# Another order of the matmuls in a feed, another order of the query loads, and a prologue in which the first maxima pass and the second group's projection alternate

## The diff under test

- `FEED` sets the order in a feed: it was unit, score eight times; it is five such pairs, then score, unit three times.
- In a block the queries' low part (`low_queries`) is sent right behind the high part; before, the DMA of the maxima's rows came between them on SyncE. That DMA is now issued by ScalarE behind its own copy, and TensorE transposes the maxima ahead of the last chunk's sums instead of behind them.
- The loads of the next stage's inputs (`next_stage`) are issued at other places in SyncE's order.
- In the prologue the ternary transposes come ahead of the second group's projection, and the 64 units of the first maxima pass alternate with it: in each quarter keys, 8 units, values, 8 units. The projection has banks of its own (`ps_z`, `ps_o`), and the second block's queries come behind the second quarter.

```diff
--- before.py
+++ after.py
@@ -40,6 +40,7 @@
 UP = UNITS // NP
 QUARTER_PAIR = 2
 VALUE_BANK = NMB - 1
+FEED = "msmsmsmsmssmsmsm"
 LATE_SUMS = NKC - 4
 NT = L // P
 LN1, LN2, LN3 = range(3)
@@ -324,7 +325,6 @@
 
                 for t in range(NQB):
                     keys_quarter(stage, b, s, t)
-                next_stage(stage, b, s)
 
             def next_stage(stage, b, s):
                 for t in range(2):
@@ -348,12 +348,6 @@
             def next_queries(b, k):
                 load_x(xq[:], batch_of(b, k + 1), (k + 1) % NQB).then_inc(xq_ld, 16)
                 load_w(wq[:], 0, (k + 1) // NQB % NG).then_inc(wq_ld, 16)
-
-            def maxima(f, k):
-
-                sp.wait_ge(mcp, f + 1)
-                both = qst[k % 2][RM0:RM0 + 2].rearrange("p h (q x) -> p (h q) x", x=P)
-                sp.dma_start(both.bitcast(F32), mrow[:].bitcast(F32)).then_inc(q_cur, 16)
 
             def store_context(n, i, stage):
                 wait_alone(sp, cbias, n + 2, passed)
@@ -418,8 +412,6 @@
                             store(bb, s - AGE[LN3])
                         if not last and 0 < s - KEY_STEP <= NQB:
                             keys_quarter(bb * NG + NG + 1, bb, NG + 1, s - KEY_STEP - 1)
-                if not last:
-                    next_stage(b * NG + NG + 1, b, NG + 1)
 
             sp.dma_start(rows[0:1, 8:10, :], band.rearrange("a (b n) -> a b n", b=2)).then_inc(band_ld, 16)
             sp.dma_start(bias[:], bqkv).then_inc(bias_ld, 16)
@@ -435,6 +427,7 @@
             for k in range(NST):
                 sp.sem_inc(c_st[k], 16)
             keys(0, 0, 0)
+            next_stage(0, 0, 0)
             sp.wait_ge(stk_ones, 4)
             sp.wait_ge(mask_ok, 2)
             for par in range(2):
@@ -444,11 +437,12 @@
             queries(0, 0)
             low_queries(0, 0)
             next_queries(0, 0)
-            keys(1, 0, 1)
-            queries(1, 1)
-            low_queries(1, 1)
+            for t in range(NQB):
+                keys_quarter(1, 0, 1, t)
+                if t == 1:
+                    queries(1, 1)
+                    low_queries(1, 1)
             next_queries(0, 1)
-            maxima(0, 0)
 
             def batch(b, last):
                 for i in range(NBLK):
@@ -457,6 +451,8 @@
                         if not (last and i >= NBLK - 2):
                             wait_alone(sp, qproj, n + 3, passed)
                             next_queries((n >> 4) & (NB - 1), i + 2)
+                        if i == 0:
+                            next_stage((n >> 2) + 1, (n >> 4) & (NB - 1), 1)
                         if projects(i, last):
                             block_quarter((n >> 2) + 1, (n >> 4) & (NB - 1), s + 1, i % NQB)
                         if i == NBLK - 1:
@@ -466,9 +462,6 @@
                         wait_alone(sp, sc, (n + 1) * (HG * NKC), passed)
                         if not (last and i >= NBLK - 2):
                             queries(n + 2, i + 2)
-                        if not (last and i == NBLK - 1):
-                            maxima(n + 1, i + 1)
-                        if not (last and i >= NBLK - 2):
                             low_queries(n + 2, i + 2)
                         if i == NBLK - 1:
                             load_second_tile((n >> 4) & (NB - 1), last)
@@ -566,14 +559,18 @@
 
             def feed(n, i, p, last):
 
-                for c in (2 * p, 2 * p + 1):
-                    for h in range(HG):
-                        u = HG * c + h
+                k, u = UP * p, UP * p
+                for what in FEED:
+                    if what == "s":
+                        c, h = divmod(k, HG)
+                        score(n, i, c, h, head=i == 0 and c == 0)
+                        k += 1
+                    else:
                         if projects(i, last) and p == QUARTER_PAIR + 1 and u < UP * p + NMB and u % NMB == VALUE_BANK:
                             pe.wait_ge(v_cp, (n >> 2) * NQB + (NQB + i % NQB + 1))
                         if not (last and i == NBLK - 1):
                             unit(u, n + 1, i + 1, (n >> 2) + 1 if i % NQB == NQB - 1 else None)
-                        score(n, i, c, h, head=i == 0 and c == 0)
+                        u += 1
 
             def context(n, i, p):
 
@@ -616,10 +613,10 @@
                         pe.wait_ge(mred, (n + 1) * UNITS + UP * (p + 1))
                         values_of(i % NQB, ps_m[:, VALUE_BANK, :])
                 for c in pe_sums(i):
+                    if c == NKC - 1 and not (last and i == NBLK - 1):
+                        maxima_to_rows(n + 1)
                     if c >= LATE_SUMS:
                         chunk_sums(n, i, c)
-                if not (last and i == NBLK - 1):
-                    maxima_to_rows(n + 1)
                 pe.wait_ge(padd, added(n, i) + additions(i))
                 column_sums(acc, False, True).then_inc(zdone, 1)
                 context(n, i, NP - 2)
@@ -716,16 +713,29 @@
             pe.sem_inc(zdone, 1)
             keys(0)
             queries(0, ps_m[:, 0, :])
-            keys(1, 1)
-            queries(1, ps_m[:, 0, :])
             ternary()
             pe.wait_ge(had_ld, 16)
             pe.wait_ge(mask_ld, 2 * HG * 16)
             pe.wait_ge(tern_c, 5)
+            pe.wait_ge(q_lo, 1)
+            pe.wait_ge(wkv_ld, 64)
+            for t in range(NQB):
+                if t > 0:
+                    pe.wait_ge(k_lo, NQB + t)
+                keys_of(1, t, ps_z[:, :])
+                for u in range(UNITS // NQB * t, UNITS // NQB * t + UNITS // NQB // 2):
+                    unit(u, 0, 0, 0)
+                if t > 0:
+                    pe.wait_ge(v_cp, NQB + t)
+                values_of(t, ps_o[:, :])
+                for u in range(UNITS // NQB * t + UNITS // NQB // 2, UNITS // NQB * (t + 1)):
+                    unit(u, 0, 0, 0)
+                if t == 1:
+                    queries(1, ps_s[:, 0, :])
+            pe.wait_ge(k_lo, 2 * NQB)
+            pe.wait_ge(v_cp, 2 * NQB)
+            maxima_to_rows(0, first=True)
             pe.wait_ge(q_lo, 2)
-            for u in range(UNITS):
-                unit(u, 0, 0, 0)
-            maxima_to_rows(0, first=True)
 
             def batch(b, last):
                 for i in range(NBLK):
@@ -754,22 +764,30 @@
                 nc.scalar.activation(vst[:, s % 2, t * (QB // P):(t + 1) * (QB // P), :].rearrange("p c d -> p (c d)"),
                                      bank, ACT.Copy).then_inc(v_cp, 1)
 
-            def keys(stage, s, q=None):
+            def keys(stage, s, kbank, vbank, q=None):
                 for t in range(NQB):
                     if t == 0 and q is not None:
                         act.wait_ge(q_stk, q * NSTK)
                     if t >= 2:
                         act.wait_ge(k_stk[t % 2], stage * (2 * NSTK) + NSTK)
-                    keys_of(stage, s, t, ps_m[:, 0, :])
-                    values_of(stage, s, t, ps_m[:, 1, :])
+                    if t == 2 and q is not None:
+                        act.wait_ge(q_stk, (q + 1) * NSTK)
+                    keys_of(stage, s, t, kbank)
+                    values_of(stage, s, t, vbank)
+                    if t == 1 and q is not None:
+                        act.wait_ge(k_stk[0], stage * (2 * NSTK) + NSTK)
+                        queries(q, q, ps_s[:, 0, :])
 
             def queries(f, k, bank):
                 act.wait_ge(qproj, f + 1)
                 nc.scalar.activation(hi[:, 0], bank, ACT.Identity, bias=bias_of(0, k // NQB)).then_inc(q_hi, 1)
 
-            def maxima_rows(f):
+            def maxima_rows(f, k):
                 act.wait_ge(mtr, f + 1)
                 nc.scalar.activation(mrow[:], ps_m[0:2 * HG * NQB, 1, 0:P], ACT.Copy).then_inc(mcp, 1)
+                both = qst[k % 2][RM0:RM0 + 2].rearrange("p h (q x) -> p (h q) x", x=P)
+                act.wait_ge(mcp, f + 1)
+                act.dma_start(both.bitcast(F32), mrow[:].bitcast(F32)).then_inc(q_cur, 16)
 
             def exponential(n, i, c, h):
 
@@ -804,7 +822,7 @@
                         keys_of(stage + 1, i // NQB + 1, t, ps_z[:, :], 1)
                         values_of(stage + 1, i // NQB + 1, t, ps_m[:, VALUE_BANK, :])
                 if not (last and i == NBLK - 1):
-                    maxima_rows(n + 1)
+                    maxima_rows(n + 1, i + 1)
                 act.wait_ge(pv, n * NKC + 2 * NKC)
                 act.wait_ge(cst, (n + 1) * 16)
                 nc.scalar.activation(obuf[:], ps_o[:], ACT.Copy).then_inc(oz_cp, 1)
@@ -862,13 +880,11 @@
             act.wait_ge(band_mx, 1)
             nc.scalar.activation(band_e, band_row, ACT.Exp, bias=band_s[:, 0:1], accum_out=band_s[:, 1:2]).then_inc(band_ex, 1)
             act.wait_ge(bias_ld, 16)
-            keys(0, 0)
+            keys(0, 0, ps_m[:, 0, :], ps_m[:, 1, :])
             act.wait_ge(k_stk[0], 2 * NSTK)
             queries(0, 0, ps_m[:, 0, :])
-            keys(1, 1, 1)
-            act.wait_ge(k_stk[0], 2 * (2 * NSTK))
```

(25 more changed lines are left out.)

## The computation

```python
# B, L, D, H, hd = 4, 2048, 512, 16, 32
bias = where(col_mask, -inf, 0)                       # the top 3 of the softmax of the band
q = (x @ Wq.T + bq).reshape(B, L, H, hd)              # k, v alike
scores = einsum('bqhd,bkhd->bhqk', q, k) / sqrt(hd) + bias
attn = softmax(scores, axis=-1)
ctx = einsum('bhqk,bkhd->bqhd', attn, v).reshape(B, L, D)
y = layernorm(x + ctx @ Wo.T + bo) * gamma + beta
x1 = layernorm(x + y)
xh = x1 @ hadamard(512)
xq = 4-bit rounding of xh with a scale per row
out = layernorm(x1 + einsum('bsi,oi->bso', xq, ternary(w)))
```

## Baseline

| what | value |
|---|---|
| time, median of 3 runs | 4854.95 us (4854.8 to 4855.31) |
| the profiled execution | 4854.98 us, span 4853.2 us |
| TensorE (PE) busy | 4667.6 us, 96% |
| GpSimd (POOL) busy | 3642.9 us, 75% |
| VectorE (DVE) busy | 3318.9 us, 68% |
| ScalarE (ACT) busy | 2596.1 us, 53% |
| unit, L544, 4096 matmuls | 1872.0 us busy, 57.6 us idle before them |
| score, L559, 4096 matmuls | 1635.5 us busy, 12.2 us idle before them |

### Profiler output for the unedited kernel

The page is one execution under the profiler, slowest core; times in us unless marked ns, Lnnn a source line. Parts: engine busy times, 40 slices in busy tenths (PEclk is TensorE's granted clock), DMA queues, the critical chain, the costliest instruction groups (busy, mean ns, idle before and its releaser), DMA issues.

```text
span 4853.2 us, 83960 instructions
## 1 busy us (share of the span) xinstructions
PE 4667.6 (96%) x24152; PEld 2375.4 (49%) x24152; DVE 3318.9 (68%) x5886; ACT 2596.1 (53%) x4891; POOL 3642.9 (75%) x1215
## 2 busy tenths in 40 slices
PE   7999999999899999999989999999999999999987
PEld 4445545554544555554454454555545444554434
DVE  3776676666777666666767767666676776667637
ACT  1455555554555555555455555555545655555545
POOL 1687777887488887777748877788875888877885
PEclk8899999999999999999999999999999999999998
DMA  9113232324411333322441223333334123332112
GB/s 207 32 40 71 58 72 63 70 66 105 127 40 43 66 70 69 75 62 64 114 112 41 56 60 71 67 66 67 76 112 99 50 48 66 70 68 59 29 53 72
DMA packets 245915, 346.30 MB, mean 71 GB/s; under 512 B 14801, under 2 KB 100561, under 8 KB 245458
## 3 DMA queue, kind: packets, MB, share of 16 engines
q1 hardware_dynamic: 245458, 340.73, 29.6%
HBM read 205.33 MB, written 33.55 MB: 49 GB/s over the span
## 4 chain that ended last, share of the span: by engine, by line
PE 78%; POOL 7%; DMA 6%; issue 4%; DVE 2%; ACT 1%; SPq 1%; POOLq 0%; ACTq 0%; DVEq 0%
PE ps_m L544 25%; PE ps_s L559 19%; PE ps_o L585 15%; PE ps_z L564 5%; DMA qst<-lo 5%; PE ps_z L531 4%; PE ps_m L505 3%; PE ps_z L499 3%; POOL acc L1117 3%; POOL prob L1143 1%; POOL prob L1147 1%; PE ps_s L505 1%; POOL prob L1132 1%; PE ps_s L499 1%; POOL prob L1126 1%
## 5 line engine op out<-in xcount | busy, mean ns | idle before, releaser
L926 DVE TENSOR_REDUCE umax<-ps_m 128x1 f32<-128x512 f32 x4096 | 2497.1, 681 | 757.7 <-PE ps_m L544 757.7
L1117 POOL TENSOR_TENSOR acc<-acc,prob 128x2048 f32<-128x2048 f32 x624 | 2858.2, 4580 | 151.2 <-ACT prob L783 101.7
L783 ACT ACTIVATE prob<-ps_s 128x512 f32<-128x512 f32 x4096 | 2131.5, 609 | 940.9 <-PE ps_s L559 927.1
L544 PE MATMUL ps_m<-kst,qst 97*128 97x512 f32 x4096 | 1872.0, 460 | 57.6 <-DMA qst<-lo 36.9
L559 PE MATMUL ps_s<-qst,kst 99*128 99x512 f32 x4096 | 1635.5, 400 | 12.2 <-ACT prob L783 9.9
L544 PEld LDWEIGHTS ps_m<-kst,qst 97*128 97x128 f32 x4096 | 777.7, 190 | 996.0 <-DVE umax L926 738.0
L585 PE MATMUL ps_o<-prob,vst 128*32 128x512 f32 x8192 | 976.7, 600 | 0.0
L559 PEld LDWEIGHTS ps_s<-qst,kst 99*128 99x128 f32 x4096 | 780.2, 191 | 138.9 <-ACT prob L783 31.5
L1117 POOL TENSOR_TENSOR acc<-prob 128x2048 f32<-128x2048 f32 x64 | 291.1, 4548 | 401.2 <-ACT prob L783 401.2
L585 PEld LDWEIGHTS ps_o<-prob,vst 128*32 128x32 f32 x8192 | 228.0, 110 | 530.8 <-issue 331.1
L1101 POOL TENSOR_TENSOR obuf<-obuf,zinv 128x512 f32<-128x512 f32 x64 | 82.4, 1287 | 442.1 <-ACT obuf L810 442.1
(11 more groups left out here) (114 smaller groups left out, 2528.8 us busy)
## 6 DMA issues: line engine op xcount, KB each, us to landing
xk<-in_xT_dram SPq DMA_DIRECT2D x66, 1024.0 KB, 8.6
xq<-in_xT_dram SPq DMA_DIRECT2D x65, 1024.0 KB, 5.8
kst<-hi SPq DMA_DIRECT2D x128, 256.0 KB, 6.8
qst<-hi SPq DMA_DIRECT2D x128, 256.0 KB, 5.2
wq<-in_wT_dram SPq DMA_DIRECT2D x65, 256.0 KB, 6.1
kst<-lo SPq DMA_DIRECT2D x64, 256.0 KB, 5.6
qst<-lo SPq DMA_DIRECT2D x64, 256.0 KB, 3.9
ctxT_dram<-obuf SPq DMA_DIRECT2D x64, 256.0 KB, 2.4
```

What stands on the lines that cost most here:

```text
L544: nc.tensor.matmul(ps_m[:, u % NMB, :], qst[k % 2][0:RSTACK, h, qt * P:(qt + 1) * P], kst[k // NQB % 2][0:RSTACK, h, kb * QB:(kb + 1) * QB ...
L783: nc.scalar.activation(prob[:, c % NPB, h, :], ps_s[:, (i * HG * NKC + HG * c + h) % NSB, :], ACT.Exp, scale=SCALE).then_inc(ex, 1)
L926: nc.vector.tensor_reduce(umax[:, m, kb:kb + 1], ps_m[:, u % NMB, :], AX.X, ALU.max).then_inc(mred, 1)
L1117: nc.gpsimd.tensor_tensor(acc[:], a, prob[:, c % NPB], ALU.add).then_inc(padd, 1)
```

## Forecast, written ahead of the run

TensorE was taken to set the pace, 96% busy, with VectorE spacing a feed's last maxima. Savings of 65 + 37 + 10 = 112 us gave 4743 us, between 4695 and 4805.

## Timing with the edit

New time over old: 0.9747, so faster.

The changed kernel takes 4734.11 us (median of 4 runs, 4731.29 to 4736.44) against 4855.13 us before: the ratio is 0.9747 with a 95% interval of 0.973 to 0.9764, so it is 121 us, 2.5%, faster. The profiled execution's span fell from 4853.2 to 4734.6 us, 118.6 us.

The account below looks back on a forecast made before the run.

Parts of the forecast that it names:

- Its reason: In a feed, the last maxima matmul becomes the last matmul; it can't start before the fifth reduction is done, near 2123.7.
- the feed's term: Feeds of 8 maxima and 8 scores: 0.15 us saved each, 76 us over eight feeds in 63 blocks, counted as 65.
- The deduction: In the feed's saving, 76 us counted as 65, as GpSimd's additions end only one to two microseconds before TensorE needs them.
- The block's end: At a block's end the queries' low half lands before the last context product ends; 36.9 us of waits go, counted 37.
- The prologue: From the landing of the queries, second projection and maxima reductions interleaved end near 131 instead of 140.8 us: 10 us saved.
- the maxima between two products: In the prologue, each quarter has twice about 3.5 us of exposed reductions beside its two products.
- that of a product: In the prologue, each projection product costs 3.6 to 3.7 us, two of them in each of four quarters.
- The way in which it could have come out slower: In a feed, last three scores wait for exponentials, 0.1 us each; 76 us lost, about 4884 us; chance of slower 0.04.

## Review

### Why the prediction was right, and which of its terms was off

**The main cause: a feed that ends on a maxima matmul.** Of the 121 us, 81 are the feed's: with the old order of eight pairs put back alone the kernel took 4815.26 us instead of 4734.11, and the period from feed to feed was 6.20 instead of 6.05 us. The prediction walked the feed through and found 0.15 us, which is what the trace shows in the first three of four batches. Its reason held too. In the old feed the eighth maxima matmul could not start before VectorE had freed its bank, and a score had to follow it, so the context product came 4.34 us after the feed's start. Now the maxima matmul is last, no score comes behind it, and the context product comes 4.20 us after the start. What holds the last matmuls of a feed is now ScalarE: the sixth score waits for the third exponential and starts 2.55 us into the feed, the eighth at 3.61, and the last maxima matmul at 3.87, about 0.2 us after its bank is free (in the old feed the eighth maxima matmul, which waited for the bank alone, started at 3.67). With only the last pair swapped (seven times maxima, score, then score, maxima) the kernel took 4752.19 us and the period was 6.07 us, so the matmul at the end carries most of it. The earlier place of the two neighbouring scores adds 0.02 us in the first three batches and 0.10 in the last.

**The size of the feed's term was taken too low.** The prediction had 504 times 0.15 = 76 us and took off 11 for the additions on GpSimd, to 65. Measured were 81. The deduction came to next to nothing: with the new feed the matmuls of the final column sums waited 13.8 us for the additions, and with the old one put back 13.8 too. Summing by how much the first of these matmuls starts later than usual behind its predecessor, TensorE lost 15.3 us with the new feed and 14.5 with the old. More weight loads wait (28 against 6), but in 20 of these places the matmul starts 0.41 us behind its predecessor, as in blocks without a wait. And 0.15 us holds for the first three batches only. The last batch is code of its own behind the loop. In it the exponentials begin 0.78 us into a feed instead of 0.93, the last maxima matmul starts at 3.73 instead of 3.87, and the period is 5.95 us where the old feed, paced by VectorE, keeps 6.19. Averaged over the last batch's feeds the gain is 0.22 us, so its 120 feeds gave about 9 us more than 0.15 each would. Why the exponentials begin earlier there is not shown. Summed from feed to feed within the batches the traces give it 85 us; the three stretches with the token phases between batches were 10 us longer in the changed kernel than with the old feed, but they range from 524 to 534 us in sum over all eight traces, and no run ties this to the feed.

**The block's end: 37 us predicted, 38 measured.** With the old order of the query loads and the old place of the transpose the kernel took 4771.95 us, and the first matmul of a block waited 0.59 us for the low half of the queries again. The reason given, that the low half no longer goes out behind the maxima's rows, is the one that holds: with the transpose alone back in its old place, 4735.17 us. Whether the order of the two loads does it or the second engine that issues one of them, no run separates. The prediction left out that the transpose ahead of the last sums does most of the same work by itself. With only the loads' order put back the kernel took 4745.0 us, 11 us more, not 37. The two parts remove the same wait, so their worths (27 us for the transpose alone, 37 for the order alone) don't add.

**The prologue: 10 us predicted, 3 to 4 measured.** From the arrival of the first queries to the first score it took 75.5 us before and 72.3 after, and 72.0 in a kernel with the new prologue alone. Two prices in the prediction's walk were too low. The first is that of the maxima between two products: it took 3.5 us for each of the eight groups of eight, 28 in all, and from one product to the next they took 3.99 to 4.97 us, the last one 5.39 to its last reduction, 35.2 in all. The second is that of a product, taken as 3.6 to 3.7 us, as they cost one behind the other. In between the maxima, three of them took 5.3 to 5.5 us: 5.54 - 3.73, 5.29 - 3.60 and 5.36 - 3.73 are 5.1 us more. Against that, one product was counted that cost nothing there, since the keys of the first quarter ran at 58.45 us, before the first queries arrived at 66.53, and the other three key products took only 3.03 us each before the next maxima matmul. From that arrival to the last reduction it took 66.9 us instead of the 61.3 reckoned, and 71.6 before. The windows of five products in the changed kernel (stretch and length, busy time of PE, PEld, DVE, ACT, POOL, then the granted clock, DMA share, GB/s) show what made the three long:
```profile
70.81:76.11 5.30, 5.30 (x34) 5.30 (x32) 1.80 (x3) 0.00 (x0) 0.00 (x0) 0.64 0.02 5
87.44:90.94 3.50, 3.50 (x34) 3.49 (x32) 2.06 (x4) 0.00 (x0) 0.00 (x0) 1.00 0.00 0
94.93:100.06 5.13, 5.13 (x9) 2.11 (x8) 1.40 (x3) 0.00 (x0) 0.00 (x0) 0.67 1.06 228
108.06:113.18 5.12, 5.12 (x34) 5.12 (x32) 2.15 (x4) 0.69 (x1) 0.00 (x0) 0.67 0.19 28
124.51:128.00 3.49, 3.49 (x33) 3.49 (x32) 2.06 (x4) 0.00 (x0) 0.00 (x0) 1.00 0.06 21
```
The long ones ran in part at the lower of the clock's two levels (0.50, which is 1.2 GHz), the short ones at 1.00. Multiplied by the granted clock, 5.30, 5.13 and 5.12 us are 3.39, 3.44 and 3.43 at full clock, against 3.49 and 3.50 for the short ones, so the clock accounts for all of their extra time. TensorE had stood still for 11 us ahead of 58.45 us, and waits for VectorE within every run of maxima matmuls. The kernel before had 0.92 from 60 to 80 us and 1.00 from 80 to 100, with the products back to back. Its pass of maxima alone ran at 0.61 and 0.50 in the next two stretches of 20 us, at no loss, since VectorE set its pace at 0.6 us per reduction. Mixing the two brought the low clock to products that VectorE does not pace. The other 1.5 us went at the end: from the last reduction to the first score it took 5.4 us instead of 3.9, with the rows' DMA at 3.81 us instead of 2.38. The 5.9 us by which the first score came earlier in the two traces contain 2.7 us by which the first queries happened to arrive earlier; that arrival varies by 3 us among kernels alike up to there.

**The way in which it could have come out slower**, as the prediction had it, was that each of the last three scores waits for an exponential and pays 0.1 us for a weight load that is not hidden. The scores do wait, 1481 times against 61. But the sixth alone pays in full: in the trace it starts with its weight load 0.33 us after the fifth (182.60 and 182.93), the next matmul comes 0.34 us behind it, and all that follow come 0.23 to 0.26 us apart. The wait ahead of the seventh and eighth shows in their weight loads only. The Trainium skill, page "TensorE: Matmul & The Clock Gate", section "Step-by-step: what each phase is for", says that TensorE pulls weight loads ahead of running matmuls and leaves the matmuls in program order. The trace agrees: a matmul whose weights came early follows at 0.23 us, one whose load was held by a wait starts with the load, and its successor comes 0.34 us later.

**The sum.** 81 for the feed, 38 for the block's end and 3 for the prologue are 122 us, and 121 were measured: the three parts add. The prediction's 112 us fell short of the 121 by 9: against these parts it had 16 too few for the feed, 1 too few for the block's end and 7 too many for the prologue. That the errors partly cancelled was luck.

### What to carry to other kernels

When TensorE feeds two engines in turn, put last in each group the matmul whose bank comes free last: whatever follows it in the same group is delayed for nothing. Then look for what holds the matmuls ahead of it: here the exponentials, and 0.15 us by which they began earlier moved the last matmul by as much. Send a load that later work needs as soon as its own data is there, and behind nothing that waits for another engine. Before mixing a stage paced by another engine with one paced by TensorE, allow for the lower clock on part of the TensorE work (here three of eight products took 5.3 to 5.5 us instead of 3.6 to 3.7), and price what is left exposed between the products from the whole time of such a group.

### What the runs showed of the hardware

- The same projection product took 3.6 us or 5.3 us in the prologue, according to the moments in which the lower clock was granted. Which product it hits changes between kernels with the same prologue: the keys of the second quarter took 5.29 us in the kernel with the prologue alone and 3.60 in the changed kernel. The whole stayed at 71 to 72.5 us.
- Weight-load waits that the profile puts down to an engine are a poor measure of cost. Those of scores on ScalarE rose from 31.5 to 352.6 us, while those of maxima matmuls on VectorE fell from 738.0 to 310.2, and the feeds gained 81 us. Those of the final column sums on GpSimd differ by 13 us between the two orders of the feed (31.4 and 18.0 us), while their matmuls wait 13.8 us with either. A wait of a weight load costs when it reaches the matmul: one that starts together with its weight load has its successor 0.34 us later instead of 0.23.
- ScalarE's eight exponentials of a feed take 4.03 us when the scores come by the new order and 4.13 by the old one, with no change in their work: by the old order the last of them wait for their scores.
